# Routing and scattering of each sequence moved in pieces beside the attention heads of the next two

### Which function is being tuned?

```python
mod = (silu(c) @ wmod).reshape(8, 6, 1, 128)
sa, ca, ga, sb, cb, gb = (mod[:, i] for i in range(6))     # ga, gb: sign kept, size at least 0.25
h = layernorm(x) * (1 + ca) + sa
x = x + ga * causal_attention(h, W_K, W_Q, W_V, W_O)
h = layernorm(x) * (1 + cb) + sb
score = relu(h @ rw1 + rb1) @ rw2 + rb2                     # [tokens, 8]
gate = softmax over the two highest scores of a token, 0 elsewhere
y = sum over e of gate[:, e] * (relu(h @ W1[e] + b1[e]) @ W2[e] + b2[e])
x = x + gb * y
```

### What was edited?

Routing moves into the `attention` block. Sequence b-1 goes through the gating, the layernorm, the hidden layer and the scores while the heads of b are computed, and sequence b-2 through picking, places and scatters. TensorE's part is cut in ten pieces, each at a fixed head of the sixteen and all through bank 0 of ps_proj (`side_bank`), between the weighted sum and the third score tile; the other engines have their parts (`side`) at fixed heads too. The last sequence and the rest of the one before are run behind attention by `drain`, which calls the same functions with b = 8 and b = 9. The loop over turns becomes a loop over sequences with 16 heads written out. Picking is done by single sequences instead of groups. Moments of the layernorm, the second copy of the records and the splitting of W1 (experts 0 to 5) go to GpSimd; W2 is loaded behind the heads into acc's free rows and split by ScalarE and VectorE in the drain, into aw, which the projections no longer need. The fill of the slot lists with empty records is ordered by sequence: part b of each list before the scatters of b. Constants of the routing are made in `prepare`. `mix_experts` loses its routing part; its tiles are unchanged.

```diff
--- before.py
+++ after.py
+PIECES = {0: ("score_cols", 2), 1: ("rows", 2), 3: ("acc", 1), 5: ("place", 2), 8: ("ln", 1), 11: ("hidden0", 1), 12: ("hidden1", 1),
+          13: ("hidden2", 1), 14: ("hidden3", 1), 15: ("scores", 1)}
...
+        side_bank = proj(0)
...
+        def sequences(engine, sequence):
+            sequence(0, (), first=True)
+            sequence(1, (1,))
+            sequence(2, (1, 2))
+            with engine.Fori(3, B - 1) as b:
+                sequence(b, (1, 2))
+            sequence(B - 1, (1, 2), last=True)
+        def drain(side, spots=(0,)):
+            for b, stages in ((B, (1, 2)), (B + 1, (2,))):
+                for j in range(HEADS):
+                    for spot in spots:
+                        side(j, b, stages, spot)
+        def at_piece(j, b, stages):
+            if j in PIECES and PIECES[j][1] in stages:
+                name, lag = PIECES[j]
+                return name, b - lag
+            return None
...
+            def fill(b, t):
+                wait(sp, filled[t], b * 16)
+                lists = dram["slots"][0:SPARE, :].rearrange("(e r) c -> e r c", e=E)[2 * t:2 * t + 2, bass.ds(b * S, S), :]
+                sp.dma_start(lists.rearrange("e (p j) c -> p e (j c)", p=P), empty.to_broadcast([P, 2, NT * RECORD])).then_inc(filled[t], 16)
+            def load_w1(r):
+                sp.wait_ge(made["ln"], r + 2)
+                sp.dma_start(w1_raw, dram["W1"][bass.ds(r, 1), :, :].rearrange("a p n -> p (a n)")).then_inc(w1_loaded, 16)
...
+            def find_rstd(r):
+                mean, half_gap, var, st = (part_of[n] for n in ("mean", "half_gap", "var", "stats"))
+                each = chain(moments, r * 3)
+                wait_apart(pool, measured, r + 1)
+                nc.gpsimd.tensor_tensor(mean[:], st[:, :, 1], st[:, :, 4], ALU.add)
+                nc.gpsimd.tensor_tensor(half_gap[:], st[:, :, 1], st[:, :, 4], ALU.subtract)
+                each(nc.gpsimd.tensor_tensor(var[:], st[:, :, 2], st[:, :, 5], ALU.add))
+                nc.gpsimd.tensor_scalar(mean[:], mean[:], 0.5, None, ALU.mult)
+                nc.gpsimd.tensor_scalar(half_gap[:], half_gap[:], 0.5, None, ALU.mult)
+                each(nc.gpsimd.tensor_scalar(var[:], var[:], 1.0 / D, LN_EPS, ALU.mult, ALU.add))
+                each(nc.gpsimd.tensor_tensor(half_gap[:], half_gap[:], half_gap[:], ALU.mult))
+                nc.gpsimd.tensor_tensor(var[:], var[:], half_gap[:], ALU.add).then_inc(rstd_done, 1)
+                wait_apart(pool, rstd_done, r * 2 + 1)
+                nc.gpsimd.tensor_tensor(part_of["rstd"][:], var[:], keep["power"][:, 0:NT], ALU.pow).then_inc(rstd_done, 1)
...
+            def scatter(r, n):
+                k, t = n % CHOICES, n // CHOICES
+                if n == 0:
+                    wait_apart(pool, slots_ready, r + 1)
+                    wait_apart(pool, weights_ready, r + 1)
+                    wait_apart(pool, both_rows, r + 1)
+                    for part in range(SEQ_TURNS):
+                        wait_apart(pool, filled[part], r * 16 + 16)
+                nc.gpsimd.indirect_dma_start(out=dram["slots"], in_=part_of["records"][:, k, t, :], in_offset=None,
+                                             out_offset=bass.IndirectOffsetOnAxis(ap=part_of["slot"][:, k, t:t + 1], axis=0)
+                                             ).then_inc(scattered, 16)
...
+            SCATTERS = {(10, 0): 0, (10, 1): 1, (11, 0): 2, (11, 1): 3, (12, 0): 4, (12, 1): 5, (13, 0): 6, (14, 0): 7}
+            def side(j, b, stages, spot):
+                if 1 in stages and (j, spot) == (5, 1):
+                    find_rstd(b - 1)
+                if 2 in stages:
+                    r = b - 2
+                    if (j, spot) == (4, 1):
+                        second_rows(r)
+                    if (j, spot) in SCATTERS:
+                        scatter(r, SCATTERS[(j, spot)])
+                    if (j, spot) == (14, 1) and not (isinstance(r, int) and r >= B - 2):
+                        split_w1(r, False)
+                    if (j, spot) == (15, 1) and not (isinstance(r, int) and r >= B - 2):
+                        split_w1(r, True)
...
+            def gate_acc(r):
+                if isinstance(r, int) and r == B - 1:
+                    act.wait_ge(last_sum, 1)
+                else:
+                    act.wait_ge(summed, r * SEQ_TURNS + (SEQ_TURNS + 1))
+                wait(act, made["score_cols"], r)
+                nc.scalar.activation(part_of["gated"][:], seq(acc, r), ACT.Copy,
+                                     scale=keep["mod"][:, GATE_A, bass.ds(r, 1)]).then_inc(gated, 1)
...
+            def side(j, b, stages, spot=0):
+                if 1 in stages:
+                    r = b - 1
+                    if j == 2:
+                        gate_acc(r)
+                    if j == 8:
+                        modulate(r)
+                    if j == 9:
+                        h_hi(r)
+                    if 11 <= j <= 14:
+                        rectify(r, j - 11)
+                if 2 in stages:
+                    r = b - 2
+                    if j == 1:
+                        copy_rows(r)
+                    if j == 4:
+                        exp_gap(r)
+                if isinstance(b, int) and b == B and j in (3, 4, 5, 6, 7, 10, 12, 14):
+                    split_w2_hi((3, 4, 5, 6, 7, 10, 12, 14).index(j))
...
+            def centre_rows(r, half):
+                vec.wait_ge(rstd_done, r * 2 + 2)
+                wait(vec, w1_lo, r - 1)
+                for t in (2 * half, 2 * half + 1):
+                    last = nc.vector.tensor_scalar(part_of["ln_rows"][:, t, :], rows_at(x, r, t), part_of["mean"][:, t:t + 1],
+                                                   part_of["rstd"][:, t:t + 1], ALU.subtract, ALU.mult)
+                if half:
+                    last.then_inc(rows_ready, 1)
...
+            def side(j, b, stages, spot=0):
+                if 2 in stages:
+                    r = b - 2
+                    if j == 0:
+                        copy_scores(r)
+                        find_best(r, 0)
+                    if j == 1:
+                        first_of_equals(r, 0)
+                    if j == 2:
+                        find_best(r, 1)
+                    if j == 3:
+                        first_of_equals(r, 1)
+                        take(r)
+                    if j == 4:
+                        count(r)
+                    if j == 5:
+                        read_place(r)
+                    if j == 8:
+                        find_slots(r)
+                    if j == 9:
+                        weigh(r)
+                if 1 in stages:
+                    r = b - 1
+                    if j == 3:
+                        add_rows(r)
+                    if j == 4:
+                        measure(r)
+                    if j in (6, 7):
+                        centre_rows(r, j - 6)
+                    if j == 10:
+                        h_lo(r)
+                    if j == 15:
+                        bias_scores(r)
+                if isinstance(b, int) and b == B and j in (4, 5, 6, 7, 8, 11, 13, 15):
+                    split_w2_lo((4, 5, 6, 7, 8, 11, 13, 15).index(j))
...
+            def piece_of(name, r):
+                if name == "acc":
+                    pe.wait_ge(gated, r + 1)
+                    for t in range(NT):
+                        last = nc.tensor.transpose(side_bank[:, t * P:(t + 1) * P], part_of["gated"][:, t * P:(t + 1) * P], ident[:])
+                elif name == "ln":
+                    pe.wait_ge(rows_ready, r + 1)
+                    for t in range(NT):
+                        last = nc.tensor.transpose(side_bank[:, t * P:(t + 1) * P], part_of["ln_rows"][:, t, :], ident[:])
+                elif name.startswith("hidden"):
+                    at = slice(int(name[6:]) * P, (int(name[6:]) + 1) * P)
+                    pe.wait_ge(h_lo_done, r + 1)
+                    last = product(nc, side_bank, keep["rw1"][:, 0, at], keep["rw1"][:, 1, at], h_cols(r, 0), h_cols(r, 1))
+                elif name == "scores":
+                    for f in range(FT):
+                        pe.wait_ge(read[f"hidden{f}"], r + 1)
+                        last = nc.tensor.matmul(side_bank[0:E, :], keep["rw2"][:, f, :], part_of["relu"][:, f, :], start=(f == 0),
+                                                stop=(f == FT - 1))
...
+            BEFORE = {"score_cols": ("scores", 0), "rows": ("score_cols", 0), "acc": ("rows", -1), "place": ("acc", 1), "ln": ("place", -1),
+                      "hidden0": ("ln", 0), "hidden1": ("hidden0", 0), "hidden2": ("hidden1", 0), "hidden3": ("hidden2", 0),
+                      "scores": ("hidden3", 0)}
+            def side(j, b, stages, spot=0):
+                found = at_piece(j, b, stages)
+                if found:
+                    name, r = found
+                    before, step = BEFORE[name]
```

(180 more changed lines are left out.)

739 lines of the change are left out of this document (299 added, 440 removed).

### What did one profiled run look like?

The page is one execution under the profiler, slowest core; times in us unless marked ns, Lnnn a source line. Parts: engine busy times, 40 slices in busy tenths (PEclk is TensorE's granted clock), DMA queues, the critical chain, the costliest instruction groups (busy, mean ns, idle before and its releaser), DMA issues. The chain is left out here.

```text
span 1144.6 us, 26379 instructions
## 1 busy us (share of the span) xinstructions
PE 991.9 (87%) x6585; PEld 890.6 (78%) x6585; DVE 909.7 (79%) x2554; ACT 790.0 (69%) x2018; POOL 554.0 (48%) x845
## 2 busy tenths in 40 slices
PE   4499999999999999999999999998977208999960
PEld 4389999999999999999999999997433108988860
DVE  6789898989898989898989898988875306777755
ACT  2488888888888888888888888886744005555530
POOL 4234444444444444444444444444537765777764
PEclk9799999999999999999999999999988659999985
DMA  7244353435353444353444344431412216656626
GB/s 171 83 131 124 114 140 98 122 116 137 101 138 101 135 122 119 101 154 104 119 119 130 109 119 119 126 87 34 124 28 63 70 64 208 213 206 209 208 91 225
DMA packets 102316, 142.58 MB, mean 125 GB/s; under 512 B 17944, under 2 KB 56736, under 8 KB 102272
## 3 DMA queue, kind: packets, MB, share of 16 engines
q1 hardware_dynamic: 94464, 130.59, 39.5%
q0 software_dynamic: 4544, 9.38, 2.4%
q10 hardware_dynamic: 3264, 2.10, 0.7%
HBM read 18.99 MB, written 28.64 MB: 42 GB/s over the span
## 5 line engine op out<-in xcount | busy, mean ns | idle before, releaser
L596 POOL TENSOR_SCALAR probs<-probs,inv_sum 128x512 f32<-128x512 f32 (+3 forms) x512 | 266.2, 533 | 427.3 <-DVE inv_sum L707 427.3
L664 ACT ACTIVATE probs<-probs,neg_max 128x512 f32<-128x512 f32 (+3 forms) x512 | 285.2, 567 | 4.8 <-DVE neg_max L722 3.2
L703 DVE TENSOR_TENSOR pt_lo<-ps_probsT,pt_hi 128x896 fp32r<-128x896 f32 (+1 forms) x256 | 207.9, 823 | 63.1 <-ACT pt_hi L643 59.6
L722 DVE CUSTOM_DVE_ANT_0 probs<-ps_scores,mask 128x512 f32<-128x512 f32 (+3 forms) x512 | 238.3, 484 | 12.0 <-PE ps_scores L796 5.7
L643 ACT ACTIVATE pt_hi<-ps_probsT 128x896 fp32r<-128x896 f32 (+1 forms) x256 | 166.7, 703 | 104.6 <-PE ps_probsT L818 104.5
L89 PE MATMUL ps_out<-pt_hi,v_hi 128*128 128x256 f32 (+2 forms) x512 | 166.6, 325 | 2.3 <-DVE pt_lo L703 2.2
L90 PE MATMUL ps_out<-pt_lo,v_hi 128*128 128x256 f32 (+2 forms) x512 | 165.8, 324 | 0.0
L91 PE MATMUL ps_out<-pt_hi,v_lo 128*128 128x256 f32 (+2 forms) x512 | 165.8, 324 | 0.0
L795 PE MATMUL ps_scores<-k_twice,q_both 128*128 128x256 f32 (+2 forms) x512 | 162.8, 329 | 1.8 <-DMA k_pad<-k_lo 1.2
L818 PE MATMUL ps_probsT<-ident,probs 128*128 128x128 f32 x1280 | 160.8, 272 | 0.5 <-POOL probs L596 0.5
L796 PE MATMUL ps_scores<-k_pad,q_both 128*128 128x256 f32 (+2 forms) x512 | 160.5, 324 | 0.0
(11 more groups left out here) (195 smaller groups left out, 2301.5 us busy)
## 6 DMA issues: line engine op xcount, KB each, us to landing
k_twice<-k_hi SPq DMA_DIRECT2D x256, 128.0 KB, 2.3
w_in<-hT SPq DMA_DIRECT2D x39, 512.0 KB
slots<-empty_records SPq DMA_DIRECT2D x32, 520.0 KB, 3.1
w_in<-aw SPq DMA_DIRECT2D x64, 256.0 KB, 2.3
k_pad<-k_lo SPq DMA_DIRECT2D x128, 128.0 KB, 2.4
tile_in<-slots SPq DMA_DIRECT2D x39, 130.0 KB, 2.3
h_in<-hT SPq DMA_DIRECT2D x8, 512.0 KB, 3.0
w_raw<-in_L_ffn_W SPq DMA_DIRECT2D x16, 256.0 KB, 2.9
```

What stands on the lines that cost most here:

```text
L596: nc.gpsimd.tensor_scalar(probs[u][:, at], probs[u][:, at], inv_sum[:, u, k:k + 1], 1.0, ALU.mult, ALU.mult).then_inc(normed, 1)
L664: nc.scalar.activation(probs[u][:, s_cols(qt)], probs[u][:, s_cols(qt)], ACT.Exp, bias=neg_max[:, u, k:k + 1], scale=-1.0, accum_out=row_s ...
L703: nc.vector.tensor_tensor(pt_lo[:, a:b], ps_pt[:, a:b], f32(pt_hi[:, a:b]), ALU.subtract).then_inc(pt_lo_done, 1)
L722: nc.vector.tensor_tensor_reduce(probs[u][:, s_cols(qt)], ps_s[k % 2][:, 0:WIDTH[qt]], mask[:, S - WIDTH[qt]:S], -SM_SCALE, HUGE, ALU.add, ...
```

### How long did it take before?

| | before |
|---|---|
| time, median of 3 runs | 1150.03 us (1146.18 to 1151.31) |
| the profiled execution: its time, its span | 1146.4 us, 1144.6 us |
| mean granted TensorE clock | 0.944 |
| TensorE busy (PE) | 991.9 us, 87% |
| VectorE (DVE) | 909.7 us, 79% |
| ScalarE (ACT) | 790.0 us, 69% |
| GpSimd (POOL) | 554.0 us, 48% |

### What was predicted before the run?

The prediction took TensorE to bound attention and GpSimd's scatters the tail of routing. It summed 1150 - 85 + 60 + 30 = 1155, plus 2 to 3 us for constants, to 1158 us, 8 times in 10 between 1128 and 1188.

### Did it help?

New time over old: 1.0289, so slower.

The changed kernel takes 1180.83 us (median of 4 runs, 1179.21 to 1185.63) against 1148.11 us for the kernel before (4 runs, 1146.03 to 1151.31): ratio 1.0289, 95% interval 1.0246 to 1.0333, 2.9% slower. The profiled execution has a span of 1180.5 us.

What follows compares the result with a forecast made beforehand.

Steps and rivals of the forecast that it cites:

- TensorE bounds attention and has nothing free: Attention, 100 to 780 us: TensorE busy in all 680 us at full clock, VectorE in 609, ScalarE in 583.
- Some 85 us go from the part behind attention: Between attention's last matmul and the first expert tile: routing takes 145 us alone, of which 85 us go.
- a chain of 60 us stays: Behind attention: gate, turn, layernorm, hidden pieces, scores, picks, places, eight scatters and their landing, 60 us to the first tile.
- TensorE's share of the routing costs 60 us in attention: In attention: one sequence's routing takes 8.3 us of TensorE; with places and the last sequences in part, 60 us.
- New stalls of 4 us per sequence: In attention: new stalls from VectorE's uneven added work and hand-offs of a shared bank, about 30 us.
- VectorE's portions: In attention: VectorE's added 11 us per sequence come unevenly, the third and the sixth to seventh head above all.
- the hand-offs of a shared bank: In attention: routing hands off a bank that projections also need, part of the 4 us of stalls per sequence.
- VectorE's spare 10 us per sequence: In attention: VectorE has 10 us of each sequence's 94 free.
- 11 us of new work: In attention: VectorE gets some 11 us more per sequence from the moved routing.
- 2 to 3 us for constants made earlier: Ahead of attention: GpSimd now makes the routing constants there, adding 2 to 3 us.
- the side, slower: Whole kernel: slower given chance 0.51, against 0.37 for faster and 0.12 for within half a per cent.

### Why was the prediction right, and where it was short?

The main cause: the change saved 82 us behind attention and added 116 us to attention. Routing was taken from a stretch whose end was bounded by GpSimd's scatters, with TensorE busy for 5 of 50 us, and put into one where TensorE had no free time. The 145 us between attention and the first expert tile became 62, but attention grew by 116 us. About 60 of these are TensorE's own work for routing. That such work is paid one for one was shown by a kernel that left 4.5 us per sequence of it out (parts of the router's hidden layer and scores, so that tokens went to other experts): attention got 31.8 us shorter for 31.7 us left out, and the whole took 1142.51 us against 1180.83. The other 56 us came with the interleaving: 32 are TensorE standing idle (waits for VectorE at the returns of a longer loop among them), some 7 are stretches at half clock, and the rest the trace doesn't resolve.

Point by point:

- *TensorE bounds attention and has nothing free.* Right: busy in 680 of 680 us before.
- *Some 85 us go from the part behind attention, a chain of 60 us stays.* Right: 82 went, 62 stayed.
- *TensorE's share of the routing costs 60 us in attention.* Right as far as tested: half of that work, 4.5 of 8.8 us per sequence, was taken out of the hidden layer and the scores, and all of it came back; that the rest costs its own time too is argued from TensorE having nothing free.
- *New stalls of 4 us per sequence, 30 us.* This term is the one that was mis-sized: all that attention lost beyond TensorE's own work was 56 us. Some 7 of them are returns of the loop and some 7 are half clock, neither of which the prediction had; that leaves some 42 us, against 30, for the waits that it did name, VectorE's portions and the hand-offs of a shared bank, and for what the trace doesn't resolve. That mechanism was right and its size too small. With x added to the turned rows ahead of the picks in VectorE's queue, so that the bank comes free 1.1 us earlier, the kernel took 1172.60 us, some 7 less; with six of VectorE's eleven small dependent steps left out it took 1166.43, some 14 less. The prediction set VectorE's spare 10 us per sequence against 11 us of new work. The new work measured 9 us, so on average it fitted (from 100 to 780 us VectorE was busy for 609 of 680 us, or 82 us in a sequence of 91.8, where the prediction wrote 94, and is now for 568, or 91 in one of 109). But it doesn't come where the gaps are: at the fourth head of a sequence it fell between a score tile and TensorE's next operands, and TensorE stood for 1.8 us.
- *Not in the prediction: the loop.* Its body went from 4 heads to 16, and at every return VectorE idles for 2.3 to 2.4 us and ScalarE for 1.6; TensorE has no such stop of its own but waits 1.9 us for VectorE, and the sequence gets 2 us longer. With only that done to the kernel before, it took 1162.43 us against 1147.66; with the loop written out in the changed kernel it took 1169.35, some 9 us less. The Trainium skill, in "Runtime: NRT & Kernel Launch", section "Instruction fetch mechanics", says that "branching breaks sequential prefetch": a jump to code outside the two pages at hand waits for a fetch. The trace agrees in what it shows: reads of instructions at the moment of the return (four in 4 us, where the kernel before has none from 150 to 760 us) and VectorE and ScalarE idle for "issue" behind it, with no such pause at the returns of the short body or between sequences in straight code. How large a page is, no run here shows.
- *Not in the prediction: the clock.* Behind TensorE's waits of 1.8 us at the fourth head the granted clock fell from 1 to 0.5, which is 1.2 GHz, for 3.4 us in four of six sequences, and once at a return of the loop. The fourth and fifth heads took 15.5 us together in sequence 2, which has such a stretch, and 14.0 in sequence 4, which has none; the five cost some 7 us of the 56. Each of the two edits at the fourth head alone, x first or no tie-break, made the stretches there go.
- *2 to 3 us for constants made earlier.* Wrong: TensorE's first projection for attention starts at 48.27 us before and at 48.36 after; GpSimd made the constants in 1.9 us (39.8 to 41.7 us) of a gap in which it had stood idle.

The forecast was 1158 us from a base of 1150, a loss of 8 us; measured were 1180.83 against 1148.11, a loss of 33. The term of the stalls was 26 us short, more than all the rest. The side, slower, came out, and the reason given for it held; but the prediction gave slower only 0.51, so that the side was hardly more than an even bet, and the range held the result because it reached 30 us to either side. The losses that were found don't turn it round either: with x added first, no tie-break and the sequences written out, the kernel took 1157.69 us, 0.9% slower than before (0.7 to 1.1%). Of the 90 us by which its attention is longer than before, some 30 are still not TensorE's own work, and in 15 of them it stands idle. In that trace TensorE waits in each sequence 0.7 us for VectorE's read of the bank at the fourth head, 0.7 us for another such read at the sixth, 0.2 to 0.4 us for GpSimd's probabilities at the seventh and 0.3 us or less at the ninth, tenth and last. What taking any of these away would bring was not tested.

### What carries over to other kernels?

Before moving a stage beside another, set the moved work of the engine that bounds the host stage against what is saved: here it was 60 us of TensorE against 82, so the plan had 22 us for everything else that attention would lose, and even the version with three losses taken off lost 30. Where much of the saved time is another engine's (here the scatters of GpSimd), one could move that engine's part alone and leave the bounding engine's work where it finds room; that was not tried here. In a pipeline at 100% on one engine and 90% on the next, put reads that free a shared bank ahead of small dependent steps in the queue (7 us here), and keep the loop's body short or write it out (9 us here).

### What did the runs show of the hardware that I had not expected?

A loop body of 16 heads costs about 2 us per return (the last head of a sequence took 11.8 us against 9.8; five returns and slow first iterations made 15 us in the kernel before). VectorE and ScalarE idle there, and instructions are read in the same 4 us; TensorE only waits for VectorE. A body of 4 heads returned 29 times and code written out passed the same places with no such pause. And waits of 1.8 us on a TensorE that had been at full clock for 20 to 215 us were followed, in four of six sequences and not in the other two, by 3.4 us at half clock; waits of 0.7 us (x added first) and of 1.1 us (no tie-break) at the same place were followed by none.
